# A decoder layer: a new VectorE and ScalarE order in self-attention, and the second expert bias on VectorE

## The diff under test

In self-attention VectorE's steps are put in another order. The layernorm of a tile is done two passes ahead as a whole (`ln_b` with offset -2), behind the normalising of the queries and ahead of the softmax sums. Statistics of three layernorms are interleaved and their dummy copies (`dve_wait`) give way to plain waits. The keys' scaling (`kn`) and half of the block-diagonal value copies (`VBD`) go to ScalarE.

In the expert loop the second layer's bias is no longer a third product on TensorE, from three bfloat16 parts that VectorE split during cross-attention; it is added by VectorE while it takes the product out of PSUM, from a bias table that one DMA spreads over all partitions at the start. ScalarE then scales that sum, behind the SiLU of a later block instead of ahead of it.

```diff
 # ScalarE
+            def k_norm(t, p):
+                act.wait_ge(a["cap"], t + 1)
+                if later(t, 1):
+                    act.wait_ge(a["knT"], t)
+                nc.scalar.activation(kn[:, :, :], bank[1][:, 0:DH].unsqueeze(1).broadcast_to([P, PB, DH]), ACT.Copy,
+                                     scale=rinv[:, HEADS:HEADS + 1]).then_inc(a["kn"], 1)
+            def v_bd(t, p):
...
+                for h in range(2):
+                    v = nc.scalar.copy(VBD[h * DH:(h + 1) * DH, p, 1, 0, h * DH:(h + 1) * DH], vS[SEQ:2 * SEQ, p, :])
+                v.then_inc(a["v1"], 1)
...
                 stage_of(lambda t, q: exp_half(t, q, 0), i, p, 1)
                 stage_of(lambda t, q: exp_half(t, q, 1), i, p, 1)
+                stage_of(k_norm, i, p, 0)
                 stage_of(lambda t, q: o_T(t, q, 0), i, p, 2)
                 stage_of(lambda t, q: o_T(t, q, 1), i, p, 2)
+                stage_of(v_bd, i, p, 1)
...
             def y_out(t, q):
-                act.wait_ge(hs["L2"], t + 1)
+                act.wait_ge(hs["y_sum"], t + 1)
...
-                nc.scalar.activation(yb[:, t % YB, :], bank[6 + q % 2][:, 0:D], ACT.Copy, scale=xin[:, t % XB, D + 1:ROW])\
+                nc.scalar.activation(yb[:, t % YB, :], y_sum[:, q % 2, :], ACT.Copy, scale=xin[:, t % XB, D + 1:ROW])\
...
                 of_tile(x_copy, i, q, -1)
+                of_tile(silu, i, q, 0)
                 of_tile(y_out, i, q, 3)
-                of_tile(silu, i, q, 0)
 # VectorE, self-attention
-                stage_of(ln_b, i, p, -1)
+                stage_of(ln_stats, i, p, -2)
+                stage_of(ln_wait, i, p, -2)
                 stage_of(sums, i, p, 0)
-                stage_of(ln_a, i, p, -2)
-                stage_of(tail_b, i, p, 4)
+                stage_of(ln_var, i, p, -2)
+                stage_of(z_stats, i, p, 4)
+                stage_of(y_stats, i, p, 3)
                 if isinstance(i, int) and 2 <= 2 * i + 1 < ALL_SPLITS:
                     split_slice(2 * i + 1)
-                stage_of(tail_a, i, p, 3)
+                stage_of(z_wait, i, p, 4)
+                stage_of(y_wait, i, p, 3)
                 stage_of(x_lo, i, p, -1)
+                stage_of(z_mean, i, p, 4)
+                stage_of(y_mean, i, p, 3)
+                stage_of(z_var, i, p, 4)
+                stage_of(y_scale, i, p, 3)
                 stage_of(normalise, i, p, 0)
+                stage_of(tail_c, i, p, 4)
+                stage_of(ln_b, i, p, -2)
                 stage_of(v_bd, i, p, 1)
                 stage_of(softmax, i, p, 1)
-                stage_of(tail_c, i, p, 4)
...
 # VectorE, cross-attention and expert loop
-                if 2 <= i < 2 + 6:
-                    split_b2(i - 2)
...
+            def y_add(t, q):
+                dve.wait_ge(hs["L2"], t + 1)
+                if later(t, 2):
+                    dve.wait_ge(hs["yb"], t - 1)
+                V.tensor_tensor(y_sum[:, q % 2, :], bank[6 + q % 2][:, 0:D],
+                                b2_all[:, bass.ds(known[t], 1), :].rearrange("p n d -> p (n d)"), ALU.add)\
+                 .then_inc(hs["y_sum"], 1)
...
                 of_tile(b1_column, i, q, -1)
+                of_tile(y_add, i, q, 3)
                 of_tile(gates, i, q, 0)
 # TensorE, expert loop
                 for c in range(NH):
-                    M(bank[6 + q % 2][:, 0:D], gT[:, q % 2, c * P:(c + 1) * P],
-                          wl2_sb[:, bass.ds(e, 1), c, :].rearrange("h n d -> h (n d)"), start=(c == 0), stop=False)
-                M(bank[6 + q % 2][:, 0:D], ones_b[0:3, :], b2_part[:, bass.ds(e, 1), :].rearrange("r n d -> r (n d)"),
-                  start=False, stop=True).then_inc(hs["L2"], 1)
+                    m = M(bank[6 + q % 2][:, 0:D], gT[:, q % 2, c * P:(c + 1) * P],
+                          wl2_sb[:, bass.ds(e, 1), c, :].rearrange("h n d -> h (n d)"), start=(c == 0), stop=(c == NH - 1))
+                m.then_inc(hs["L2"], 1)
```

More of the change, by code:

```diff
@@ L88, in decoder @@
         causal = sb("causal", [P, HEADS // 2, SEQ], BF16)
-        seen = sb("seen", [P, 2])
         ones = sb("ones", [P, 1])
@@ L119, in decoder @@
         wl2_sb = sb("wl2_sb", [P, NE, NH, D])
[L120 to L123, removed]
+        b2_all = sb("b2_all", [P, NE, D])
+        y_sum = sb("y_sum", [P, 2, D])
         X = sb("X", [P, T, D])
@@ L250, in decoder @@
         a = {n: sem("a_" + n) for n in (
-            "stats", "rstd", "xn", "xT_ps", "xT", "xhi", "xlo", "kv", "q", "sq", "vS", "v", "ssq", "pow",
+            "stats", "rstd", "xn", "xT_ps", "xT", "xhi", "xlo", "kv", "q", "sq", "vS", "v0", "v1", "ssq", "pow",
             "cap", "qn", "kn", "knT", "kT", "qT_ps", "qT", "s", "exp", "sum", "norm", "pT_ps", "pT",
@@ L261, in decoder @@
             "ids", "xg", "T_ps", "T", "sc_ps", "sc", "scored", "sh", "ex", "top", "picks", "picked", "before", "pos", "where",
-            "slot_f", "slot", "pex", "gates", "gate", "b2", "sent0", "sent1", "tableA", "tableB")}
+            "slot_f", "slot", "pex", "gates", "gate", "sent0", "sent1", "tableA", "tableB")}
         hs = {n: sem("h_" + n) for n in (
             "x0", "x1", "x2", "x3", "w0", "w1", "w2", "w3", "T1", "xT", "L1", "b1_now", "silu", "gT",
-            "L2", "y", "yb", "put0", "put1", "put2", "put3", "put4", "put5", "put6", "put7", "b1")}
+            "L2", "y_sum", "yb", "put0", "put1", "put2", "put3", "put4", "put5", "put6", "put7", "b1")}
         o = {n: sem("o_" + n) for n in (
@@ L285, in decoder @@
         CROSS_END = T + 3
-        CONSTS = 19
+        CONSTS = 18
         TABLE_A, TABLE_B = 15, 15
@@ L357, in of_tile @@
             fn(t, (q - back) % JB)
-        def dve_wait(sem_, value):
-            nc.vector.wait_ge(sem_, value)
-            nc.vector.tensor_copy(seen[:, 1:2], seen[:, 0:1])
         def pool_copy(dst, src):
@@ L518, in _ @@
                                     pattern=[[1, P]], channel_multiplier=-1).then_inc(consts, 1)
-            nc.gpsimd.affine_select(out=part[:, :], in_=ones[0:3, :].broadcast_to([3, 3]), compare_op=ALU.is_equal, fill=0.0,
-                                    base=0, pattern=[[-1, 3]], channel_multiplier=1).then_inc(consts, 1)
             nc.gpsimd.iota(eoff[:, :], pattern=[[CAP, NE]], base=0, channel_multiplier=0,
@@ L533, in _ @@
             nc.gpsimd.dma_start(wl2_sb[:, :, :, :], wl2).then_inc(w_ffn, 16)
+            nc.gpsimd.dma_start(b2_all[:, :, :].rearrange("p n d -> p (n d)"), bl2.partition_broadcast(P)).then_inc(w_ffn, 16)
             def norms(t, p):
@@ L629, in send @@
                   .then_inc(f[f"sent{g % 2}"], 16)
-            pool.wait_ge(b["vo"], NVO)
-            nc.gpsimd.dma_start(b2_sb[:, :], bl2.partition_broadcast(3)).then_inc(w_ffn, 16)
             body(T, 0)
@@ L683, in squares @@
                 if later(t, 2):
-                    act.wait_ge(a["v"], t - 1)
+                    act.wait_ge(a["v0"], t - 1)
+                    act.wait_ge(a["v1"], t - 1)
                 nc.scalar.activation(vS[:, p, :], bank[1][:, DH:2 * DH], ACT.Copy).then_inc(a["vS"], 1)
@@ L695, in q_T @@
                 nc.scalar.activation(kT[:, p, :], bank[6][:, 0:P], ACT.Copy).then_inc(a["kT"], 1)
+            def k_norm(t, p):
[5 more added lines that the diff above has]
+            def v_bd(t, p):
+                act.wait_ge(a["vS"], t + 1)
+                if later(t, 2):
+                    act.wait_ge(a["o"], 2 * (t - 1))
+                for h in range(2):
+                    v = nc.scalar.copy(VBD[h * DH:(h + 1) * DH, p, 1, 0, h * DH:(h + 1) * DH], vS[SEQ:2 * SEQ, p, :])
+                v.then_inc(a["v1"], 1)
             def exp_half(t, p, c):
@@ L907, in _ @@
             V = nc.vector
-            V.memset(seen[:, :], 0.0)
             V.memset(VBD[:, :, :, 0, :], 0.0).then_inc(zeroed, 1)
@@ L923, in vo_split, with ln_stats, ln_wait, ln_var @@
                  .then_inc(b["vo_lo"], 1)
-            def ln_a(t, p):
+            def ln_stats(t, p):
                 V.bn_stats(st[:, :], X[:, bass.ds(t, 1), :].rearrange("q a d -> q (a d)")).then_inc(a["stats"], 1)
-                dve_wait(a["stats"], 3 * t + 1)
+            def ln_wait(t, p):
+                dve.wait_ge(a["stats"], 3 * t + 1)
+            def ln_var(t, p):
                 V.bn_aggr(mv[:, p, :], st[:, :]).then_inc(a["stats"], 1)
@@ L930, in ln_a @@
                 V.tensor_scalar(ve[:, p, :], mv[:, p, 1:2], EPS, None, ALU.add).then_inc(a["stats"], 1)
+            def ln_a(t, p):
+                ln_stats(t, p)
+                ln_wait(t, p)
+                ln_var(t, p)
             def ln_b(t, p):
@@ L964, in normalise @@
                      .then_inc(a["qn"], 1)
[L965 to L969, removed]
             def v_bd(t, p):
@@ L974, in v_bd @@
                     dve.wait_ge(a["o"], 2 * (t - 1))
[L975 to L979, removed]
+                for h in range(2):
+                    v = V.tensor_copy(VBD[h * DH:(h + 1) * DH, p, 0, 0, h * DH:(h + 1) * DH], vS[0:SEQ, p, :])
```

(34 more changed lines are left out.)

## The program it belongs to

```python
x = _layernorm(x + attn(x))        # 16 query heads of 64, one key/value head, causal
x = _layernorm(x + xattn(x, ctx))  # 16 heads, context of 64 x 96 per sequence
x = _layernorm(x + ffn(x))         # 8 experts, the best 2 per token

# attn
xn = layernorm(x, g1); q = xn @ Wq.T; k, v = split(xn @ Wkv.T)
q, k = l2norm(q) * 4, l2norm(k) * 4
out = softmax(causal(q @ k.T)) @ v
return layernorm(out @ Wout.T, g2)

# ffn, for each expert n
h = x @ Wl1[n] + bl1[n]; a, b = h[..., :H], h[..., H:]
y = (silu(a) * b) @ Wl2[n] + bl2[n]
# y of the two best experts, weighted by their gates, is summed per token
```

## Baseline

| | before |
|---|---|
| median of 3 runs | 923.05 us (917.16 to 923.71) |
| profiled execution, its own time | 929.32 us |
| its span in the trace | 927.6 us |
| busy in the span: TensorE, VectorE, ScalarE, GpSimd | 87%, 75%, 62%, 49% |
| 90 to 320 us (self-attention), 230 us: TensorE, VectorE, ScalarE, GpSimd busy | 197.08, 211.45, 149.63, 141.57 us |
| 360 to 720 us (mostly cross-attention), 360 us: the same | 338.10, 298.48, 248.97, 139.25 us |
| 765 to 895 us (expert loop), 130 us: the same | 112.64, 52.65, 63.62, 64.88 us |
| one pass of self-attention on VectorE: `ssq`, `qn` (both halves), `kn`, `VBD` (four copies), `L` | 1.27, 1.29, 0.34, 0.79, 1.22 us |

### Profiler output for the unedited kernel

One profiled execution on the slowest core, in us unless ns is written; L12 is line 12 of the kernel. 1 busy time (PEld: TensorE's weight loads), 2 busy tenths in 40 slices (PEclk: granted clock), 3 DMA queues, 4 the chain that ended last, 5 costly groups with the idle time before them and its releaser, 6 DMA issues.

```text
span 927.6 us, 26528 instructions
## 1 busy us (share of the span) xinstructions
PE 805.2 (87%) x9276; PEld 661.1 (71%) x9308; DVE 698.7 (75%) x2067; ACT 572.6 (62%) x1348; POOL 452.8 (49%) x441
## 2 busy tenths in 40 slices
PE   3698888888888888999899999999999778788996
PEld 3576667666676676788787888887877667677762
DVE  4889999999999986899878787878788634434425
ACT  3566666666666664777666676767676545445535
POOL 5466566665666663233252535353534354554443
PEclk9999999999999999999999999999999899999998
DMA  7599999000000000000000000000000455556636
GB/s 245 88 142 142 141 146 131 5 0 0 0 0 0 0 1 3 10 7 6 10 23 12 24 12 23 13 23 13 26 13 19 126 157 169 165 170 186 201 110 232
DMA packets 69392, 64.79 MB, mean 70 GB/s; under 512 B 5702, under 2 KB 54985, under 8 KB 69168
## 3 DMA queue, kind: packets, MB, share of 16 engines
q1 hardware_dynamic: 62592, 51.42, 28.8%
q0 software_dynamic: 4624, 9.61, 2.9%
q10 hardware_dynamic: 2080, 2.49, 0.8%
HBM read 35.37 MB, written 28.58 MB: 69 GB/s over the span
## 4 chain that ended last, share of the span: by engine, by line
PE 38%; DVE 31%; issue 14%; POOL 7%; ACT 5%; another core or an unknown queue 2%; DMA 1%; DVEq 1%; SPq 0%; ACTq 0%; POOLq 0%
PE bank L1778 6%; POOL rq L539 6%; PE bank L1674 5%; PE bank L1475 4%; DVE L L984 4%; DVE ssq L948 4%; PE bank L1477 4%; PE bank L1476 4%; PE bank L1649 2%; DVE arena L961 2%; DVE VBD L977 2%; PE bank L1788 2%; DVE VBD L399 2%; PE bank L1662 2%
## 5 line engine op out<-in xcount | busy, mean ns | idle before, releaser
L399 ACT COPY VBD<-bank 64x512 f32<-64x512 f32 x192 | 111.2, 579 | 28.4 <-PE bank L1477 25.7
L539 POOL TENSOR_TENSOR rq<-ssq,mhalf 128x17 f32<-128x17 f32 x32 | 98.2, 3069 | 48.4 <-DVE ssq L948 48.4
L576 POOL TENSOR_TENSOR PR<-PR,rL 128x1024 f32<-128x1024 f32 x32 | 60.9, 1902 | 115.6 <-DVE rL L1085 115.5
L638 POOL DMA_INDIRECT zbuf<-PT,KT x71 | 69.6, 981 | 72.0 <-ACT PT L882 53.3
L1406 DVE SCALAR_TENSOR_TENSOR stage<-bank,b_now,early 128x128 f32<-128x128 f32 x142 | 43.3, 347 | 81.1 <-ACT early L874 42.4
L544 POOL TENSOR_TENSOR PR<-PR,rL 128x1024 f32<-128x1024 f32 x32 | 61.0, 1908 | 88.6 <-DVE rL L986 88.6
L874 ACT ACTIVATE early<-bank,b_now 128x128 f32<-128x128 f32 x142 | 44.7, 370 | 65.7 <-PE bank L1778 36.7
L1778 PE MATMUL bank<-xT,w_now 128*128 128x128 f32 x568 | 81.2, 288 | 2.4 <-issue 0.4
L628 POOL DMA_INDIRECT xbuf<-xg,slot x64 | 65.0, 1016 | 36.8 <-DVE xg L1280 24.2
L1778 PEld LDWEIGHTS bank<-xT,w_now 128*128 128x128 f32 x568 | 75.3, 205 | 6.2 <-issue 6.1
L1674 PE MATMUL bank<-VBD,PT 128*64 128x128 f32 x1024 | 64.7, 280 | 2.9 <-ACT PT L790 2.9
(11 more groups left out here) (253 smaller groups left out, 2431.7 us busy)
## 6 DMA issues: line engine op xcount, KB each, us to landing
w_now<-in_wl SPq DMA_DIRECT2D x71, 256.0 KB
xbuf<-blank SPq DMA_DIRECT2D x1, 17160.0 KB, 133.1
KT<-xbuf SPq DMA_DIRECT2D x71, 65.0 KB
VBD<-zbuf SPq DMA_DIRECT2D x4, 512.0 KB, 5.1
out<-X SPq DMA_DIRECT2D x8, 256.0 KB, 2.3
cT<-in_ctxT ACTq DMA_DIRECT2D x16, 96.0 KB, 2.0
zbuf<-PT,KT POOLq DMA_INDIRECT x71
wl_sb<-in_wl POOLq DMA_DIRECT2D x1, 1024.0 KB, 9.5
```

Source lines behind the costliest of these rows:

```text
L399: u = copy(VBD[h * SEQ:(h + 1) * SEQ, p, s, lo:lo + blocks, :], bank[CHUNK_BANK[c]][s * SEQ:(s + 1) * SEQ, :].rearrange("k (a d) -> k a d" ...
L539: nc.gpsimd.tensor_tensor(rq[:, :], ssq[:, :], mhalf[:, 0:HEADS + 1], ALU.pow).then_inc(a["pow"], 1)
L576: nc.gpsimd.tensor_tensor(v, v, rL[:, p, :].unsqueeze(2).broadcast_to([P, HEADS, SEQ]), ALU.mult)\
L638: nc.gpsimd.indirect_dma_start(out=zbuf, out_offset=at, in_=yb[:, t % YB, :], in_offset=None, bounds_check=K2 * TOK - 1, oob_is_err=False) ...
```

## Measured

Faster: a run takes 3.7% less time than it did.

| | before | after |
|---|---|---|
| median | 922.39 us (917.16 to 924.38, 10 runs) | 887.24 us (882.52 to 891.11, 10 runs) |
| ratio | | 0.9627, 95% interval 0.9599 to 0.9655 |
| profiled execution, its own time and its span | 929.32 us, 927.6 us | 886.28 us, 884.5 us |

What follows compares the result with a forecast made beforehand. In self-attention, VectorE's program order, with `xn` held by `PR`, was taken to set the 10.53 us period. Sum: 923 - 37 (self-attention) - 2 (cross-attention) - 4 (expert loop) = 880 us, range 862 to 900.

Steps and rivals of the forecast that it cites:

- The main cause: Self-attention: `xn` on VectorE is held by GpSimd's `PR`; moving it ahead takes 1.33 us off the 10.53 us loop.
- Less load on VectorE: Self-attention: kn 0.34 us, half of VBD 0.4 us, three dummy copies 0.15 us each leave VectorE; not fully additive.
- The total for self-attention: Self-attention: period falls from 10.53 to 9.25 us for some 29 tiles in steady rhythm, 37 us gained.
- The rival with ScalarE: Self-attention: ScalarE's added load delays squares, period 10.9 us; with expert loop stalled about 936 us; slower by over 1%: 0.02.
- The middle stage: Cross-attention: six bias operations and dummy copies go, 2 us gained.
- The step that failed: Expert loop: TensorE loses the bias product, 0.23 us per tile, 16 us over 71 tiles if TensorE-bound; 4 us counted.

## Looking back

### Why the prediction was right in its total and wrong in the expert loop

The prediction was 880 us in a range of 862 to 900; measured were 887.24 us.

**The main cause: VectorE's `xn` collided with GpSimd's `PR`.** `xn` is the layernorm of the next tile on VectorE, `PR` the product of softmax weights and reciprocal row sums on GpSimd, 1.90 us. The prediction read from the trace that `xn` takes 1.58 us because it is held until `PR` is over, and that the square sums (`ssq`) and TensorE's transpose wait behind it. That held. With the whole change the period, the time from one tile to the next, fell from 10.53 to 9.08 us. With nothing but `xn` moved ahead of the row sums, the kernel before went to 0.9708 of its time (891.7 against 918.7 us), `xn` fell from a median of 1.76 to 0.34 us, and the period from 10.53 to 9.40 us. The kernel after with `xn` put back showed both cases side by side: `xn` starting 0.15 us ahead of `PR` took 0.35 us, `xn` starting 0.26 us behind it took 1.72 us, and two passes with one such collision took 1.23 us longer than two passes of the kernel after. No data passes between the two, so what holds `xn` is taken to be something that both engines use. The Trainium skill, "SBUF — State Buffer", section "Who interferes with whom", says that VectorE and GpSimd share one pair of SBUF ports, that a VectorE operation which needs the second port and a GpSimd operation exclude each other for a whole instruction, and that the order of issue decides who waits. The trace agrees where `PR` comes first: `xn` ends 0.08 us after it. Where `xn` comes first and overlaps `PR` for 0.20 us, `PR` takes 1.95 us, only 0.05 us more than alone. That this something is a port is the statement of the Trainium skill; the runs show only that `xn` is held unless it starts clearly ahead.

Two of the prediction's readings were rough. It said that `xn` and `PR` start together; in the pass that it read, `xn` starts 0.40 us behind `PR` (158.17 and 157.77), and in the next pass at the same time, with 1.98 us. And it took 1.58 - 0.25 = 1.33 us off from one row, where the medians fell by 1.76 - 0.34 = 1.42 us.

**Less load on VectorE counts too, but second.** The prediction said that the copies given to ScalarE and the dropped dummy copies do not add up in full. Of the 1.45 us by which the period fell, the move of `xn` alone took 1.13 us (10.53 to 9.40), and one collision was worth 1.23 us counted from the kernel after. The remaining 0.2 to 0.3 us are left for the lighter VectorE and the rest of the new order, which no run separates. In whole times the shares depend on where the count starts: the move alone saved 27 of the 38 us that all of the new self-attention saved, but putting `xn` back into the kernel after cost only 11 us, because there it collided in every second pass only.

**The total for self-attention was right by two errors that cancelled.** Forecast was 9.25 us for 29 tiles, 29 x 1.28 = 37 us; measured were 9.08 us in the steady loop, 1.45 us less. But the steady loop has 22 tiles, 22 x 1.45 = 32 us, and the first and last tiles gave the other 5 of the 36.9 us. That the two met within 0.1 us is luck. The new limit is as foreseen: `PR`, then GpSimd's power -1/2 of the square sums (3.07 us), then queries and row sums, with VectorE waiting for the power.

**The rival with ScalarE: the delay came, but off the path.** As a way to a slower kernel the prediction named ScalarE, whose new copies (`kn`, half of `VBD`) would delay the squares. In the kernel after they do delay the first: TensorE's products for it end at 162.14, while ScalarE is busy with the copies until 162.67.

```profile
162.17 0.50 ACT L699 COPY VBD<-vS 64x64 f32<-64x64 f32 x2
...
162.69 1.08 ACT L668 ACTIVATE arena<-bank 128x512 f32<-128x512 f32 x2
```

But the last square ends at 163.89, and `ssq` starts only at 164.63, behind VectorE's own row sums and statistics. So the delay stays off the path, and self-attention got 36.9 us shorter.

**The middle stage: the sign as forecast, the size only roughly.** Forecast was 2 us for the bias operations and dummy copies that leave cross-attention. The way from the last square sum to the first load of the expert loop was 378.7 us in two traces with the bias on TensorE and 383.8 us in the profiled execution of the kernel before, which at 929.32 us was longer than all its timed ones. It was 376.3 us with the bias alone moved, and 375.4 to 378.3 us in four traces without bias operations and dummy copies there.

**The step that failed: the expert loop.** The prediction counted 4 us of gain there, a quarter of the 16 us of bias products that leave TensorE. The runs show a loss. The bias change by itself made the kernel 0.43% slower, some 4 us (921.87 against 918.71 us, interval 0.14 to 0.73%), although the middle stage gained; so the loop lost, by estimate, 6 us. The traces fit: the loop took 170.2 and 172.8 us in two with the bias on TensorE, and 176.4, 177.4 and 178.9 us in three with the addition on VectorE. One trace does not fit: the kernel before, bias on TensorE, took 177.5 us in that long profiled execution, so a single trace is not proof of 6 us. With no bias on any engine the loop took 171.0 us, so the product on TensorE had cost nothing that shows, and the addition on VectorE, with the way over its queue, is what costs.

Which single wait carries the 6 us was not isolated. The traces show where the new dependency appears: in the three loops with the addition ScalarE waited 8.3, 10.5 and 8.1 us for VectorE's sum before the scaled result (the second layer's result times the gate of its token, on ScalarE), and with the product on TensorE it waited 2.5, 1.1 and 1.6 us for TensorE at the same place. Everything behind the scaled result in ScalarE's order waits with it. What that order does is clear: with the scaled result back ahead of SiLU the loop closed into a ring of 2.31 us per block and took 187.9 us. TensorE's granted clock does not order the loops: its mean over the loop (1 is the 2.4 GHz level) was 0.91 to 0.93 with the addition and 0.94 to 0.95 with the product, but 0.96 in the ring, which was slowest.

One reading behind this term was wrong as well. The prediction took 19.6 us of SiLU's waits for waits for transfers. The row says "remote" and names no transfer, and in the kernel SiLU waits for TensorE's first layer and for VectorE only, so a transfer can reach it only through them. In the kernel after, these waits were 6.4 us in a window of about the same length, but SiLU's waits for TensorE rose from 25.8 to 33.9 us.

So the change is a gain of about 38 us in self-attention, less about 4 us net from moving the bias. The forecast of 880 us missed by 7 us, on the side of the term whose sign was wrong.

### What to carry to other kernels

When an operation of VectorE takes several times as long as its like elsewhere and ends with a GpSimd operation, look at who started first, and move it away from that GpSimd operation, or at least ahead of its start. A tenth of a microsecond decides: here a lead of 0.15 us was enough, and a lead of 0.08 us was not (in the last pass of the kernel after with `xn` put back, `xn` started at 303.12, `PR` at 303.20, and `xn` took 2.06 us). Taking work off the engine that looks busiest is no gain by itself: TensorE's bias product cost nothing that shows beside the loop's waits, while the addition that replaced it put a second engine and its queue into the way of each result. Whoever moves an operation between in-order queues also has to look where its consumers stand: with the addition on VectorE, the place of the scaled result was worth 10 us.

### What was not expected of the hardware

That the same instruction at the same place of a loop alternates between 0.35 and 1.72 us from pass to pass, because a wait of 0.34 us at the head of the loop decides which of two engines starts first. The one that comes second need not lose much: `PR` behind a short `xn` took 1.95 us instead of 1.90 us.

Also an operation with two inputs in SBUF is held. In the first tiles of the kernel before, ahead of the steady loop, VectorE makes like subtractions; the second of these rows started beside `PR`, which ran on GpSimd from 33.83 for 1.95 us (timeline):

```profile
28.16 0.69 DVE L918 TENSOR_TENSOR xwq_lo<-stage,xwq_hi 128x512 fp32r<-128x512 f32 x1
...
34.06 2.27 DVE L918 TENSOR_TENSOR xwk_lo<-stage,xwk_hi 96x512 fp32r<-96x512 f32 x1
```

It took 2.27 us; its next turn, at 39.3 us, took 0.69 us again. The reduction `ssq`, with one input, runs beside `PR` in 1.28 us. The same section of that page of the Trainium skill names both: on trn2, two SBUF inputs against a GpSimd operation that reads SBUF exclude each other, and a reduction never does. The trace agrees on both for `PR`.

It does not agree for GpSimd's other long operation, the power, which reads SBUF as well. The first of those rows, with its two inputs, ran its 0.69 us wholly inside a power operation (GpSimd, 26.64 to 29.71). In the steady loop another subtraction with two inputs lies inside the power that runs from 150.50 to 153.57, and takes no longer (0.28 to 0.29 us in all 32 tiles):

```profile
153.24 0.29 DVE L941 TENSOR_TENSOR xT_lo<-xT,xT_hi 128x128 fp32r<-128x128 f32 x1
```

So not every busy GpSimd holds VectorE up: in these traces `PR`, on 1024 columns, did, and the power, on 17 columns for 3.07 us, did not. What makes the difference was not tested.
